# Sends of tokens to expert slots: the wait for landing moved one tile back, six eighths instead of four ahead of the first results

### What does this kernel compute?

```python
def _L1_ffn_ref(x, router_w, w1, w2, w3):
    N_EXPERTS = 8
    TOP_K = 2
    flat = x.reshape(-1, C)
    logits = flat @ router_w.T
    probs = jax.nn.softmax(logits, axis=-1)
    topk_probs, topk_idx = jax.lax.top_k(probs, TOP_K)
    topk_probs = topk_probs / (jnp.sum(topk_probs, axis=-1, keepdims=True) + 1e-09)
    onehot = jax.nn.one_hot(topk_idx, N_EXPERTS, dtype=flat.dtype)
    gates = jnp.einsum('nk,nke->ne', topk_probs, onehot)
    h1 = jnp.einsum('nc,ehc->neh', flat, w1)
    h3 = jnp.einsum('nc,ehc->neh', flat, w3)
    h = jax.nn.silu(h1) * h3
    y = jnp.einsum('neh,ech->nec', h, w2)
    out = jnp.einsum('ne,nec->nc', gates, y)
    return out.reshape(B, T, C)
...
t = t + _L1_ffn_ref(_ln_t(t), L1_ffn_router_w, L1_ffn_w1, L1_ffn_w2, L1_ffn_w3)
```

### What does the change do?

A send of tile t waits until tile t - 2 of the same eighth or the one before has landed, by one semaphore for even and one for odd tiles, in place of a wait for its own landing, or for that of its group of two or three tiles. Eighths 0 to 5 are sent ahead of the first scatter in place of 0 to 3, so that eighths 6 and 7 are sent in pieces ahead of the scatters of tiles 0 to 5, where eighths 4 to 7 stood ahead of those of tiles 0 to 11. The waits of the other engines for an eighth's landing use the two semaphores.

```diff
--- before.py
+++ after.py
@@ -979,6 +979,7 @@
 B32 = 32
 ROW_BLOCKS = -(-HID // B32)
 RING = 6
+FIRST_SENT = 6
 
 
 TABLES = (3, 5, 7, PAIRS)
@@ -1068,7 +1069,7 @@
         center_n, sq_n, rstd_n, z_n, x_n, xt_n, l_n, below_n, exp_n, picked_n, ranked_n, slots_n, rows_n, tab_n = (
             sem(f"rt_{n}") for n in ("center", "sq", "rstd", "z", "x", "xt", "logits", "below", "exp", "picked", "ranked", "slots", "gates_in_rows", "table"))
         const_n, order_n, ids_n, router_n, dve_n, pads_n = (sem(f"rt_{n}") for n in ("const", "order", "ids", "router", "dve", "pads"))
-        sent = [sem(f"rt_sent{m}") for m in range(PAIRS)]
+        sent = [sem(f"rt_sent{odd}") for odd in range(2)]
         x_in = [sem(f"ex_x_in{i}") for i in range(4)]
         gate_n, ext_n, w13_n, w2_n, h1_n, h3_n, act_n, h_n, y_n, yc_n, eo_n, both_n, oc_n = (
             sem(f"ex_{n}") for n in ("gate", "xt", "w13", "w2", "h1", "h3", "act", "h", "y", "y_copied", "o", "o_halves", "o_copied"))
@@ -1150,6 +1151,10 @@
         def adds(n):
             return 16 * R * n
 
+        def all_sent(eng, m):
+            for odd in range(2):
+                eng.wait_ge(sent[odd], 16 * PAIR * (m + 1))
+
         with nc.Block() as block:
             @block.sync
             def _(eng):
@@ -1161,8 +1166,8 @@
                 for k in range(FTILES):
                     t = table_of(k)
                     eng.wait_ge(tab_n, t + 1)
-                    for m in range(landed, chunks_in_table(t)):
-                        eng.wait_ge(sent[m], 16 * 2 * PAIR)
+                    if chunks_in_table(t) > landed:
+                        all_sent(eng, chunks_in_table(t) - 1)
                     landed = chunks_in_table(t)
                     wait(eng, gate_n, k - 3)
                     wait(eng, ext_n, k - 3)
@@ -1210,18 +1215,17 @@
                     eng.iota(ids[:, k, :], pattern=[[1, TILES]], base=k * TOK, channel_multiplier=TILES,
                              allow_small_or_imprecise_dtypes=True).then_inc(ids_n, 1)
 
-                def send(m, first, last, at_once):
+                def send(m, first=0, last=PAIR):
                     if first == 0:
                         eng.wait_ge(slots_n, m + 1)
                         eng.wait_ge(rows_n, m + 1)
                         eng.wait_ge(z_n, Z * (m + 1))
                     for t in range(first, last):
+                        wait(eng, sent[t % 2], 16 * (m * PAIR + t - t % 2))
                         for k in range(2):
                             tile = m * PAIR + t
                             eng.indirect_dma_start(s.slot_x[:, :], bass.IndirectOffsetOnAxis(slot[:, k, tile:tile + 1], 0),
-                                                   rows[m % RING][:, k, t, :], None).then_inc(sent[m], 16)
-                        if (t + 1 - first) % at_once == 0 or t == last - 1:
-                            eng.wait_ge(sent[m], 16 * 2 * (t + 1))
+                                                   rows[m % RING][:, k, t, :], None).then_inc(sent[t % 2], 16)
 
                 def scatter(k):
                     eng.wait_ge(oc_n, k + 1)
@@ -1233,15 +1237,12 @@
                                                out[k % OUTS][some, j, :], None, bounds_check=2 * TOK - 1, oob_is_err=False).then_inc(added[k % OUTS], 16)
 
                 eng.wait_ge(s.blank_n, 16)
-                send(0, 0, PAIR, 1)
-                send(1, 0, PAIR, 1)
-                send(2, 0, 4, 1)
-                send(2, 4, PAIR, 2)
-                send(3, 0, PAIR, 2)
+                for m in range(FIRST_SENT):
+                    send(m)
                 for k in range(FTILES):
-                    m, piece = 4 + k // 3, k % 3
+                    m, piece = FIRST_SENT + k // 3, k % 3
                     if m < PAIRS:
-                        send(m, (0, 3, 6)[piece], (3, 6, PAIR)[piece], 3)
+                        send(m, (0, 3, 6)[piece], (3, 6, PAIR)[piece])
                     scatter(k)
                 all_added(eng)
 
@@ -1416,7 +1417,7 @@
                 def fill_rows(m):
                     eng.wait_ge(rstd_n, m + 1)
                     if m >= RING:
-                        eng.wait_ge(sent[m - RING], 16 * 2 * PAIR)
+                        all_sent(eng, m - RING)
                     for t in range(PAIR):
                         eng.activation(rows[m % RING][:, :, t, 0:C], xc[m % 2][:, t, :].unsqueeze(1).to_broadcast([P, 2, C]), ACT.Copy,
                                        scale=rstd[m % 2][:, t:t + 1]).then_inc(z_n, 1)
```

### Where does the old version spend its time?

The page is one execution under the profiler, slowest core; times in us unless marked ns, Lnnn a source line. Parts: engine busy times, 40 slices in busy tenths (PEclk is TensorE's granted clock), DMA queues, the critical chain, the costliest instruction groups (busy, mean ns, idle before and its releaser), DMA issues.

```text
span 883.1 us, 22780 instructions
## 1 busy us (share of the span) xinstructions
PE 775.1 (88%) x8182; PEld 485.4 (55%) x8182; DVE 617.6 (70%) x1522; ACT 430.8 (49%) x828; POOL 394.7 (45%) x450
## 2 busy tenths in 40 slices
PE   4889999999978899799898779589969999999970
PEld 4757777777766565487687523233424444334450
DVE  6568898989855676367979667487646767676754
ACT  2536666666653444445444345455434545455540
POOL 1045555454531111004455566666766774444550
PEclk9969999999996999899988899799989999999995
DMA  6026310111009930000000410422043232322109
GB/s 214 1 44 109 57 27 12 25 26 27 3 2 341 338 118 2 2 2 14 21 18 22 67 34 23 71 48 47 26 72 57 50 59 45 52 43 39 26 7 285
DMA packets 182359, 54.65 MB, mean 62 GB/s; under 512 B 157472, under 2 KB 176897, under 8 KB 182000
## 3 DMA queue, kind: packets, MB, share of 16 engines
q1 hardware_dynamic: 168688, 43.44, 23.4%
q0 software_dynamic: 8704, 8.54, 2.9%
q10 hardware_dynamic: 4864, 1.31, 0.7%
HBM read 25.19 MB, written 28.51 MB: 61 GB/s over the span
## 4 chain that ended last, share of the span: by engine, by line
PE 38%; DVE 12%; issue 4%; DMA 2%; ACT 1%; POOL 1%; SPq 1%; ACTq 0%; DVEq 0%; POOLq 0%
PE bank L1343 17%; PE bank L1364 8%; PE bank L1281 2%; PE bank L1376 2%; PE bank L1351 2%; PE bank L1368 2%; PE bank L1272 1%; PE bank L1254 1%; PE bank L1263 1%; DVE norm_T L1764 1%; PE bank L1290 1%; DVE av_og L1513 1%; POOL slot_x L1221 1%; DVE residual L1784 1%; ACT norm_T L1471 1%
## 5 line engine op out<-in xcount | busy, mean ns | idle before, releaser
L1343 PE MATMUL bank<-ex_xt,ex_w 64*128 64x512 f32 (+7 forms) x780 | 185.6, 596 | 30.7 <-DVE ex_xt L1708 19.1
L1764 DVE TENSOR_TENSOR norm_T<-norm_T,bank 128x512 f32<-128x512 f32 (+7 forms) x234 | 136.4, 591 | 97.5 <-ACT norm_T L1471 93.2
L1232 POOL DMA_INDIRECT chosen_out<-ex_out,ex_id x144 | 142.6, 990 | 114.5 <-DVE norm_T L1764 45.2
L1221 POOL DMA_INDIRECT slot_x<-rows,slots x128 | 125.1, 977 | 111.2 <-issue 64.6
L1471 ACT ACTIVATE norm_T<-bank 128x512 f32<-128x512 f32 (+7 forms) x234 | 122.7, 526 | 97.9 <-PE bank L1343 95.0
L1343 PEld LDWEIGHTS bank<-ex_xt,ex_w 64*128 64x128 f32 x780 | 72.4, 192 | 113.4 <-issue 73.5
L1364 PE MATMUL bank<-norm_T,ex_w 128*64 128x512 f32 (+7 forms) x390 | 99.9, 564 | 0.8 <-ACT ex_w L1458 0.8
L451 POOL TENSOR_TENSOR probs<-shifted,win_rden 128x512 f32<-128x512 f32 x64 | 66.7, 1042 | 13.5 <-DVE win_rden L623 7.5
L1364 PEld LDWEIGHTS bank<-norm_T,ex_w 128*64 128x64 f32 x390 | 29.2, 136 | 67.0 <-issue 62.4
L1464 ACT ACTIVATE norm_T<-bank 128x512 f32<-128x512 f32 (+7 forms) x39 | 21.8, 560 | 78.5 <-PE bank L1368 78.5
L443 POOL TENSOR_TENSOR xp<-norm_T,one_of_each 128x256 fp32r<-128x256 f32 x32 | 19.7, 615 | 83.8 <-PE ps_c L512 83.6
(11 more groups left out here) (266 smaller groups left out, 1472.7 us busy)
## 6 DMA issues: line engine op xcount, KB each, us to landing
slot_x<-blank SPq DMA_DIRECT2D x1, 17028.0 KB, 56.4
ex_x<-slot_x SPq DMA_DIRECT2D x128, 64.0 KB
norm_T<-chosen_out SPq DMA_DIRECT2D x8, 512.0 KB, 6.8
w_rows<-in_L_ffn_w_dram SPq DMA_DIRECT2D x32, 84.0 KB
wlocal_in<-in_L_conv_w_local_dram SPq DMA_DIRECT2D x6, 384.0 KB, 10.0
chosen_out<-ex_out,ex_id POOLq DMA_INDIRECT x144, 2.2
residual<-in_x_dram SPq DMA_DIRECT2D x2, 1024.0 KB, 7.0
residual<-in_x_dram SPq DMA_DIRECT2D x4, 512.0 KB, 7.6
```

The source lines that it names most:

```text
L1221: eng.indirect_dma_start(s.slot_x[:, :], bass.IndirectOffsetOnAxis(slot[:, k, tile:tile + 1], 0), rows[m % RING][:, k, t, :], None).then_i ...
L1232: eng.indirect_dma_start(s.chosen_out[:, :], bass.IndirectOffsetOnAxis(ex_id[k % OUTS][some, j:j + 1].bitcast(U32), 0), out[k % OUTS][some ...
L1343: eng.matmul(ps[b][:, 0:width(k)], w13[par][halves(i), c * HCHUNK:(c + 1) * HCHUNK], xt[par][halves(i), 0:width(k)], start=True, stop=True ...
L1764: eng.tensor_tensor(h[par][:, c, columns(c, k)], act[c % DEEP][:, columns(c, k)], ps_3[c % deep3(k)][:, columns(c, k)], ALU.mult).then_inc ...
```

### How fast was the old version?

| | |
|---|---|
| median of three runs | 885.9 us |
| profiled execution, its time | 884.9 us |
| profiled execution, its span | 883.1 us |
| TensorE matmuls busy | 775.1 us (88%) |
| VectorE busy | 617.6 us (70%) |
| ScalarE busy | 430.8 us (49%) |
| GpSimd busy | 394.7 us (45%) |
| sends, L1221 (128) | 125.1 us busy, mean 977 ns |
| scatters, L1232 (144) | 142.6 us busy, mean 990 ns |
| granted TensorE clock, mean | 0.939 |

### Did it help?

New time over old: 0.985, so faster.

The changed kernel takes 871.25 us (median of six runs, 869.53 to 873.17) against 884.79 us for the kernel before on the same chip (median of six, 883.99 to 887.3). The ratio is 0.985, 95% interval 0.9828 to 0.9873, so it is 13.5 us faster, between 11.2 and 15.2. The profiled execution took 872.92 us, with a span of 870.7 (883.1 before).

What follows compares the result with a forecast made beforehand. TensorE was taken to pace the expert stage and run dry twice: 15.7 us of waits plus 2.4 and 1.9 of slow restarts made 20.0, less some 2 for routing work. Predicted 868.0 us, range 864.5 to 873.0.

Steps and rivals of the forecast that it cites:

- the first wait: TensorE's 8.67 us wait before the matmuls at 563.13, sixth expert tile, first to need the fifth eighth; forecast to vanish.
- Both waits of TensorE would vanish: Expert stage, sixth and fourteenth tiles: TensorE's waits for turned rows, 8.67 + 7.01 = 15.7 us, were to go.
- The sends would be through near 522: GpSimd's queue: send pairs cost 2.52 in place of 3.72 us, so six eighths end near 522.
- The slow restart behind a wait: TensorE's slow matmuls after each wait: 1.9 us to gain after the first, 2.4 after the second.
- the second wait: TensorE's 7.01 us wait before the matmuls at 648.19, fourteenth expert tile, first to need the seventh eighth; forecast to vanish.
- 9.4 forecast: Fourteenth expert tile: the gain forecast from the 7.01 us wait and 2.4 us of slow restart behind it.
- routing work: VectorE and ScalarE work, packed closer beside expert tiles once the waits go; some 2 us taken off the gain.
- the 20.0: Expert stage: forecast gain of both TensorE waits with their slow restarts, before some 2 us off for routing work.
- The strongest way to no gain: GpSimd asks early for the last eighth, scatters wait some 25 us; if output buffers ran out, time stays near 886 us.
- Adding the two waits: The forecast summed TensorE's waits in the sixth and fourteenth tiles as 8.67 + 7.01 = 15.7 us of gain.
- The start of the stage isn't held by sends, so it gives nothing.: Start of the expert stage: claimed not to be held by GpSimd's sends, so no gain there.

### Why was the prediction right, and which of its terms were mis-sized?

**The main cause.** The kernel gained 13.5 us (871.25 against 884.79 us) mainly because GpSimd no longer waits for each tile's landing between sends. With that part alone the kernel took 873.04 us against 885.66 (ratio 0.9854, the same as with both parts within the interval). A pair of sends went from 3.72 to 2.52 us in the first two and a half eighths, which had waited tile by tile; the later ones had waited once per group of two or three tiles (2.0 to 3.1 us ahead of each of the first scatters). With the shorter waits alone the last send of the seventh eighth started at 628.78 in place of 639.75, before the 14th expert tile needed it: the step (from turning one tile's rows to turning the next one's) to that tile fell from 15.67 to 8.85 us and the next from 11.29 to 8.84. Of the first wait that part took only 1.9 us (8.67 to 6.80). The new order alone gained nothing (885.32 against 885.66); on top of the shorter waits, where it removes the rest of the first wait, it is worth 1.9 us by the steps, or 2.8 without a fall of the clock that isn't tied to it (below).

**Both waits of TensorE would vanish, 8.67 and 7.01 us.** They did; no matmul of the changed kernel waits over 0.2 us for loaded rows.

**The sends would be through near 522.** The last of the six eighths was issued at 525.3, at 1.26 us a send.

**The slow restart behind a wait would go too.** Right at the second wait: with 7.01 us of idle time the next 12 matmuls took 5.28 us, without it 2.85, and the two steps gave 6.83 + 2.44 = 9.3 us against 9.4 forecast. At the first wait the 1.9 us were mis-sized: they could give 0.3 at most. With the last eighth's exponential replaced by a copy no matmul of the sixth tile was slow, and yet the step to the seventh was 10.96 us, 0.30 less than the 11.26 of the kernel before. The slow matmuls had filled a wait for VectorE that is there anyway: TensorE stood 2.03 us for it without them and 0.23 us behind them, as this row of the kernel before shows:

```profile
567.15 1.43 PE L1343 MATMUL bank<-ex_xt,ex_w 64*128 64x512 f32 x4 [0.23 <-DVE norm_T L1764]
```

In the changed kernel TensorE still ran at half clock in that tile, now behind idle time from ScalarE and VectorE. The granted clock was 1.00 until 558, 0.50 from 560 to 564 and full again by 566. The Trainium skill, page "TensorE: Matmul & The Clock Gate", section "What's actually happening", holds that the default state is throttled and activity releases it, with 1.2 and 2.4 GHz as the two levels; the trace agrees, with 0.50 behind the idle stretch and 1.00 once the matmuls ran on.

**The term mis-sized most: routing work.** The forecast subtracted some 2 us for routing work of VectorE and ScalarE "packed closer beside tiles". The two waits with their restarts were put at 20.0 us, and the steps gave 8.68 - 3.77 - 0.90 + 6.83 + 2.44 = 13.3, so 6.7 were missing against the 20.0: 4.1 for two loads of ScalarE's function table and the clock that fell with them, 1.6 of the restart above, 0.9 in the step to the ninth tile, and under 0.2 at the second wait. The step to the seventh tile grew from 11.26 to 15.03 us. In the kernel before, ScalarE switched to the exponential's table and back (two loads of 1.28 us) for the last eighth's gates just ahead of and within TensorE's wait for rows (the loads ended at 555.93, the wait at 563.13), so they were free. Now they hold up the sixth tile's first activations, TensorE stands 1.82 and then 1.47 us, and its clock is at half in that stretch. With that exponential replaced by a copy, which the trace shows without either load, the step was 10.96 and the kernel took 867.56 us, a ratio of 0.9799 where the changed kernel has 0.985. Moved one tile later in the kernel before, outside the wait, the same work lengthened a step by 4.51 us.

The 0.90 us of the step to the ninth tile are a fall of the clock that isn't tied to the change: behind the same wait of 2.00 us for VectorE nine matmuls took 2.36 us in the kernel before and 3.71 in the changed one. With the shorter waits alone the step was short (11.75 us), with the new order alone long (12.63); but with the old order and the old waits it was long in two of four traces (12.64 and 12.68 against 11.73 and 11.74). What decides it stays open.

The Trainium skill, page "ScalarE: Activation LUTs", section "What ACT_TABLE_LOAD costs", puts a switch at a load of 1283 ns plus a drain of about 1380 ns. The trace of the changed kernel agrees on the load (1.28 us) and differs on the drain: the load at 554.11 started as the activation before it ended (553.50 + 0.60), and the next activation began 0.02 us behind it. The measured switch was 1.3 us.

**The strongest way to no gain: GpSimd asks too early for eighths that are not ready, scatters come late, result buffers run out.** In the changed kernel it didn't happen; VectorE never waited for a scatter. GpSimd did wait, 12.33 us, but for the rows of the seventh eighth, not 25 us for those of the last: the last eighth's rows were written by 571.6, and GpSimd was through with the scatter ahead of them only at 573.3. With the new order and the old waits for landing it happened exactly so: the first scatter came at 587.82, three tiles waited 11.8 us for result buffers, and all that the order had gained was lost. (Some of the lateness was the seventh eighth's first three tiles, which also stand ahead of the first scatter.) The forecast didn't ask what each part does alone; the new order gains only with the faster sends.

**Adding the two waits.** 8.67 + 7.01 may be added only because both deadlines moved. In the kernel before, the 14th tile started when the seventh eighth had landed, at a time that GpSimd's queue sets: with that exponential and its two loads moved into the seventh tile's way, 4.51 us more in one step, that wait shrank from 7.01 to 0.40 us and the kernel got 0.4% faster (883.73 us against 887.07), mostly since the short idle time no longer cost the clock (2.85 us in place of 5.28 for the 12 matmuls). By this, had only the first wait been removed, the second would have taken the gain back; no run shows that case alone.

**"The start of the stage isn't held by sends, so it gives nothing."** In the traced pair this holds within 0.3 us: VectorE waited 0.26 us for the first tile's load in the kernel before and not at all in the changed one. But it is a near thing. In all five traces of kernels with the old waits for landing that load started 0.8 us after GpSimd's next send, which waits for the third eighth to land, and in three of them, with edits that don't touch these sends, VectorE waited 0.91, 3.5 and 4.16 us for it. With the shorter waits the third eighth's last send started at 461.9 in place of 490.2. So some of the gain in other executions can lie here; how much isn't shown.

### What carries over to other kernels?

A wait for a transfer's landing in a queue that also issues the next transfers slows the whole queue: let it lag by a buffer, and count the queue's cost per round (here the scatter of every third tile came 43.0 us behind the last with the waits, 573.19 to 616.19, and 37.0 without, 545.31 to 582.26) before changing its order. When a wait is removed, list what other engines did during it, a table switch above all: that work moves onto the path and can drag the matmul clock down with it. Waits set by deadlines of one queue add up only if every later deadline moves too; read the absolute times at which the deadlines stand, not only the lengths of the waits.

### What did the runs show of the hardware?

Two ScalarE table loads of 1.28 us cost 4.07 us where TensorE depended on them, 1.5 more than their own length; two groups of four matmuls of 512 columns then took 1.89 and 2.08 us in place of 1.13. Which short wait lets the clock fall could not be told from its length: behind one of 1.82 us it fell to half, behind one of 2.03 us, in nearly the same place of the same tile, it stayed full, and behind one of 2.00 us in the eighth tile it stayed full in the kernel before and fell to half in the changed one. A slow restart can cost nothing: eight matmuls took 3.79 us in place of 1.9, and the step was 0.30 us longer, as the engine would have stood 2.03 us for another one anyway. Indirect sends could be issued every 1.26 us with two tiles in flight, nearly without a wait for landing. A kernel whose last exponential was a copy took 888.95 us against 885.66, 3 us that no wait changed by the edit explains; in the trace of one such run (890.26 us, on another chip) 2.0 us were a late load of the first tile and 3.2 lay in the steps behind it, mostly where matmuls ran at half clock.
